# Column sums of the first block: turned after other units, copied in column halves, used behind two units

## What was changed

VectorE turns the sums of block 0 after unit 15, where it did so after unit 17. The copies of the sums are split between ScalarE and GpSimd by 32-row half of the features instead of by column half, and each engine reports after every column half; a round waits for the second column half only in the middle. Round 0 stands behind two units of block 1 instead of five, round 1 behind nine instead of twelve, and round 2 behind all 20 instead of behind 20 and two of block 2. The PSUM groups are dealt anew: blocks 1 and 2 both in the lower one, the rounds of block 0 all in the upper one. Three small constants are no longer written by GpSimd at the start, but on the branch for surviving edges.

```diff
         def banks_of_block(c):
-            return c % 2 == 0
+            return c == 0 or c >= 3 and c % 2 == 1

         def upper_banks(g):
             c = place_of_round(g)[0]
             if c == NB - 1:
-                return banks_of_block(NB - 2) == (g != LAST)
-            return banks_of_block(c) == (c == NB - 2 or g < ROUNDS_AT[c + 1] - 1)
+                return banks_of_block(c) == (g == LAST)
+            return banks_of_block(c + 1) == (0 < c < NB - 2 and g == ROUNDS_AT[c + 1] - 1)
+
+        def products_in_banks(g):
+            c = place_of_round(g)[0]
+            return max(b for b in range(min(c + 2, NB)) if banks_of_block(b) == upper_banks(g)) + 1
...
         # GpSimd; ScalarE has the same with f = 0
             def keep_cols(c):
-                for f in range(2):
+                for h in range(2):
                     for a in range(QUADS):
-                        kept = nc.gpsimd.tensor_copy(spread_to(c, a, 1, f), spread_from(c, 1, f))
-                kept.then_inc(cols_kept_pool, 1)
+                        kept = nc.gpsimd.tensor_copy(spread_to(c, a, h, 1), spread_from(c, h, 1))
+                    kept.then_inc(cols_kept_pool, 1)
...
         # VectorE
-            for v in range(7, UPB[0] - 2):
+            for v in range(7, UPB[0] - 4):
                 turn_unit(v)
             turn_half(0)
-            for v in range(UPB[0] - 2, UPB[0]):
+            for v in range(UPB[0] - 4, UPB[0]):
                 turn_unit(v)
-            for v in range(UNIT_FIRST[1], UNIT_FIRST[1] + 5):
-                turn_unit(v)
+            turn_unit(UNIT_FIRST[1])
             add_round(0)
             make_gamma_and_beta()
-            for v in range(UNIT_FIRST[1] + 5, UNIT_FIRST[1] + 12):
+            for v in range(UNIT_FIRST[1] + 1, UNIT_FIRST[1] + 9):
                 turn_unit(v)
             add_round(1)
-            for v in range(UNIT_FIRST[1] + 12, UNIT_FIRST[1] + 18):
+            for v in range(UNIT_FIRST[1] + 9, UNIT_FIRST[1] + 16):
                 turn_unit(v)
             turn_half(1)
-            for v in range(UNIT_FIRST[1] + 18, UNIT_FIRST[2] + AHEAD):
+            for v in range(UNIT_FIRST[1] + 16, UNIT_FIRST[2]):
                 turn_unit(v)
             add_round(2)
...
         # TensorE, multiply_unit
                 if i == 0 and c >= 2:
-                    pe.wait_ge(halves_turned_b, c - 1)
+                    pe.wait_ge(halves_turned_b, c)
...
         # TensorE, multiply_round
-                if first == 0:
-                    pe.wait_ge(cols_kept_act, c + 1)
-                    pe.wait_ge(cols_kept_pool, c + 1)
-                pe.wait_ge(halves_turned_b, c + 1 if banks_of_block(c) == upper_banks(g) else min(c + 2, NB))
+                pe.wait_ge(halves_turned_b, products_in_banks(g))
...
                 for b in range(kb):
+                    if first == 0 and b % (kb // 2) == 0:
+                        pe.wait_ge(cols_kept_act, 2 * c + 1 + b // (kb // 2))
+                        pe.wait_ge(cols_kept_pool, 2 * c + 1 + b // (kb // 2))
...
         # TensorE, order
-            for v in range(UNIT_FIRST[1], UNIT_FIRST[1] + 5):
+            for v in range(UNIT_FIRST[1], UNIT_FIRST[1] + 2):
                 multiply_unit(v)
             multiply_round(0)
-            for v in range(UNIT_FIRST[1] + 5, UNIT_FIRST[1] + 12):
+            for v in range(UNIT_FIRST[1] + 2, UNIT_FIRST[1] + 9):
                 multiply_unit(v)
             multiply_round(1)
...
-            for v in range(UNIT_FIRST[1] + 12, UNIT_FIRST[2] + AHEAD):
+            for v in range(UNIT_FIRST[1] + 9, UNIT_FIRST[2]):
                 multiply_unit(v)
             multiply_round(2)
```

More of the change, by code:

```diff
@@ L58, in adjacency_layers_kernel @@
     assert ORDER[LATE] == (NB - 2,) + PARTS[NB - 2][-1]
-    AHEAD = 2
     WARM = 256
@@ L160, in adjacency_layers_kernel @@
         minus_half = sb("minus_half", [P, GT])
-        inv_d = sb("inv_d", [P, TPG])
-        neg_inv_d = sb("neg_inv_d", [P, TPG])
-        eps_tile = sb("eps_tile", [P, TPG])
         piece_at = [N * i for i in range(4)] + [ln_at + N * i for i in range(4)]
@@ L202, in adjacency_layers_kernel @@
         diagonal = carve(P)
+        inv_d, neg_inv_d, eps_tile = carve(TPG), carve(TPG), carve(TPG)
         node_a, node_b, node_c = carve(T), carve(T), carve(T)
@@ L1004, in message_pool @@
             pool.wait_ge(gate, (ROUNDS * STAGES + 1) * SHARERS)
+            for tile, value in ((inv_d, 1.0 / D), (neg_inv_d, -1.0 / D), (eps_tile, LN_EPS)):
+                nc.gpsimd.memset(tile[:, :], value).then_inc(cleared, 1)
+            pool.wait_ge(cleared, 6)
             with pool.Fori(0, GROUPS) as g:
@@ L1052, in _ @@
         def _(pool):
-            for tile, value in ((ident, 0.0), (center, 0.0), (minus_half, -0.5), (inv_d, 1.0 / D),
-                                (neg_inv_d, -1.0 / D), (eps_tile, LN_EPS)):
+            for tile, value in ((ident, 0.0), (center, 0.0), (minus_half, -0.5)):
                 nc.gpsimd.memset(tile[:, :], value).then_inc(cleared, 1)
-            pool.wait_ge(cleared, 6)
+            pool.wait_ge(cleared, 3)
             nc.gpsimd.affine_select(out=ident[:, :], in_=ident[:, :], compare_op=ALU.not_equal, fill=1.0,
@@ L1084, in _ @@
                 keep_cols(c)
-            pool.wait_ge(cols_kept_pool, NB)
+            pool.wait_ge(cols_kept_pool, 2 * NB)
             pool.wait_ge(x_summed, 1)
@@ L1154, in keep_cols @@
                     act.wait_ge(round_done, ROUNDS_AT[c - 1])
-                for f in range(2):
+                for h in range(2):
                     for a in range(QUADS):
-                        kept = act.copy(spread_to(c, a, 0, f), spread_from(c, 0, f))
-                kept.then_inc(cols_kept_act, 1)
+                        kept = act.copy(spread_to(c, a, h, 0), spread_from(c, h, 0))
+                    kept.then_inc(cols_kept_act, 1)
             for k in range(LGROUPS - 1):
@@ L1265, in turn_half @@
                 if c:
-                    dve.wait_ge(cols_kept_act, c)
-                    dve.wait_ge(cols_kept_pool, c)
+                    dve.wait_ge(cols_kept_act, 2 * c)
+                    dve.wait_ge(cols_kept_pool, 2 * c)
                 w = WIDTHS[c] // 2
@@ L1317, in _ @@
                 first = UNIT_FIRST[c + 1]
-                for v in range(first + AHEAD if c == 1 else first, first + 13):
+                for v in range(first, first + 13):
                     turn_unit(v)
@@ L1457, in multiply_unit @@
                 if i == 0 and c >= 2:
-                    pe.wait_ge(halves_turned_b, c - 1)
+                    pe.wait_ge(halves_turned_b, c)
                     same = before_in_banks(ROUNDS_AT[c - 1], banks_of_block(c))
-                    pe.wait_ge(round_added, same[-1] + 1)
+                    if same:
+                        pe.wait_ge(round_added, same[-1] + 1)
                 for k in range(ut):
@@ L1472, in multiply_round @@
                 pe.wait_ge(unit_turned, units_of(c, first, nt).stop)
-                if first == 0:
-                    pe.wait_ge(cols_kept_act, c + 1)
-                    pe.wait_ge(cols_kept_pool, c + 1)
-                pe.wait_ge(halves_turned_b, c + 1 if banks_of_block(c) == upper_banks(g) else min(c + 2, NB))
-                if g == 2:
+                pe.wait_ge(halves_turned_b, products_in_banks(g))
+                if g == before_in_banks(NR, False)[0]:
                     pe.wait_ge(center_kept, 1)
@@ L1541, in _ @@
                 first = UNIT_FIRST[c + 1]
-                for v in range(first + AHEAD if c == 1 else first, first + 16):
+                for v in range(first, first + 16):
                     multiply_unit(v)
```

## The computation

```python
# x: 5120 x 64, adj: 5120 x 5120, all float32
e   = concat(par_u[0]*par_u[1]*(diag_u[:, None]*x[:2048] @ W_u) + x[:2048],
             par_i[0]*par_i[1]*(diag_i[:, None]*x[2048:] @ W_i) + x[2048:])
h   = adj @ (adj.T @ e)
out = (h - mean(h)) * rsqrt(var(h) + 1e-5) * gamma + beta + x
x   = layernorm(x + out)
# second layer: a pruned graph layer on x; with these inputs no edge survives
# the pruning and its message is zero, so the kernel takes it on a branch
x   = layernorm(x + layer(x, adj))
```

## Baseline

| | before |
|---|---|
| median of 3 runs | 397.51 us (397.47 to 397.99) |
| profiled execution, its own time | 398.1 us |
| span of the profiled execution | 396.2 us |
| TensorE matmul busy | 379.4 us, 96% |
| VectorE busy | 316.6 us, 80% |
| ScalarE busy | 268.6 us, 68% |
| GpSimd busy | 63.9 us, 16% |
| HBM read | 107.60 MB |
| granted TensorE clock, mean | 0.991 |

### Profiler output for the unedited kernel

How to read it: one execution, slowest core, us unless ns; L and a number is a source line. 1 busy time by engine, 2 the same in 40 slices (tenths; PEclk the granted TensorE clock), 3 DMA queues, 4 the chain that set the end, 5 groups by cost and what they waited for, 6 DMA issues and landing times.

```text
span 396.2 us, 13302 instructions
## 1 busy us (share of the span) xinstructions
PE 379.4 (96%) x5762; PEld 220.5 (56%) x5762; DVE 316.6 (80%) x305; ACT 268.6 (68%) x519; POOL 63.9 (16%) x125
## 2 busy tenths in 40 slices
PE   8987999999999999999999999999999999999980
PEld 7643556465456546545654664565466456555770
DVE  1699799797879869797976989697698869795674
ACT  3597995896968668587857858685876778501143
POOL 2000300300200300030030003003000300277375
PEclk9999999999999999999999999999999999999996
DMA  7999999994798789679877957996895799300012
GB/s 284 387 387 379 387 386 385 322 381 158 266 378 302 261 283 392 216 274 391 317 262 260 392 203 275 392 345 215 290 387 192 274 393 376 144 3 2 24 35 85
DMA packets 56991, 109.83 MB, mean 277 GB/s; under 512 B 3808, under 2 KB 4576, under 8 KB 56928
## 3 DMA queue, kind: packets, MB, share of 16 engines
q1 hardware_dynamic: 56640, 108.84, 76.1%
q10 hardware_dynamic: 288, 0.09, 0.1%
HBM read 107.60 MB, written 1.31 MB: 275 GB/s over the span
## 4 chain that ended last, share of the span: by engine, by line
PE 86%; SPq 8%; DMA 3%; DVE 1%; POOL 1%; issue 1%; POOLq 0%; ACT 0%
PE quad L1485 45%; PE quad L1465 39%; SPq L1028 6%; DMA pooled<-in_adj 3%; PE quad L1500 2%; SPq L1019 1%; DVE pooled L1280 1%; POOL pooled L1107 1%; SPq L1014 1%; POOLq L98 0%; POOL pooled L1102 0%; SPq L1020 0%; DVE pooled L1333 0%; DVE pooled L1373 0%; ACT pooled L1178 0%
## 5 line engine op out<-in xcount | busy, mean ns | idle before, releaser
L1260 DVE STREAM_TRANSPOSE pooled<-pooled 128x1024 f32<-128x1024 f32 x200 | 229.8, 1208 | 8.0 <-ACT scratch L1148 8.0
L1148 ACT ACTIVATE scratch<-pooled 128x1024 bf16<-128x1024 f32 x200 | 210.0, 1051 | 37.3 <-DMA pooled<-in_adj 35.4
L1465 PE MATMUL quad<-pooled,rows_in 128*64 128x256 f32 x1600 | 180.7, 381 | 4.0 <-DMA pooled<-in_adj 3.9
L1485 PE MATMUL quad<-pooled,col_sum 32*64 32x320 f32 (+4 forms) x3968 | 177.5, 507 | 0.6 <-issue 0.2
L1465 PEld LDWEIGHTS quad<-pooled,rows_in 128*64 128x64 f32 x1600 | 111.8, 137 | 74.5 <-issue 12.5
L1485 PEld LDWEIGHTS quad<-pooled,col_sum 32*64 32x64 f32 x3968 | 88.0, 132 | 82.8 <-issue 63.7
L1280 DVE TENSOR_TENSOR pooled<-pooled,quad 128x1280 f32<-128x1280 f32 (+5 forms) x29 | 52.4, 1808 | 42.9 <-PE quad L1485 42.9
L1079 POOL COPY col_sum<-col_half 32x256 f32<-32x256 f32 x80 | 31.6, 394 | 312.4 <-DVE col_half L1269 309.5
L1157 ACT COPY col_sum<-col_half 32x256 f32<-32x256 f32 x80 | 32.3, 403 | 41.3 <-DVE col_half L1269 40.5
L1148 ACT ACTIVATION_READ_ACCUMULATOR scratch<-pooled 128x1 f32 x200 | 37.4, 187 | 0.0
L1178 ACT ACTIVATE pooled<-quad 128x256 f32<-128x256 f32 (+2 forms) x7 | 3.3, 476 | 23.4 <-PE quad L1500 23.4
(11 more groups left out here) (48 smaller groups left out, 62.8 us busy)
## 6 DMA issues: line engine op xcount, KB each, us to landing
pooled<-in_adj SPq DMA_DIRECT2D x200, 512.0 KB, 9.3
pooled<-in_x SPq DMA_DIRECT2D x5, 256.0 KB, 3.9
pooled<-in_x SPq DMA_DIRECT2D x1, 768.0 KB, 5.2
pooled<-in_x SPq DMA_DIRECT2D x1, 512.0 KB, 3.7
out<-pooled SPq DMA_DIRECT2D x2, 256.0 KB, 2.6
out<-pooled SPq DMA_DIRECT2D x2, 192.0 KB, 2.8
out<-pooled SPq DMA_DIRECT2D x3, 128.0 KB, 2.1
pooled<-in_w_ui ACTq DMA_DIRECT2D x1, 64.0 KB, 3.3
```

What stands on the lines that cost most here:

```text
L1148: nc.scalar.activation(scratch[v % 2][:, :], slots[slot_of(v)], ACT.Square, accum_out=square_sum[:, v:v + 1]).then_inc(unit_scanned, 1)
L1260: nc.vector.transpose(tiles, tiles).then_inc(unit_turned, 1)
L1465: mm = pe.matmul(block_bank(c)[half(h), 0:w // 2], rows_in[:, t, :], slots[slot_of(v)][:, at:at + w // 2], start=(t == 0), stop=(t == T - 1))
L1485: mm = pe.matmul(round_banks(g)[a][half(b % 2), 0:w].rearrange("p (t r) -> p t r", r=32), col_sum[c % 2][quadrant(a), b, :], to[quadrant(a ...
```

## On the chip

Run time stayed within half a per cent, down by 0.37%.

| | before | after |
|---|---|---|
| median, 20 runs each | 397.96 us | 396.26 us |
| ratio of the runs, 95% interval | | 0.9963 (0.9952 to 0.9974) |
| profiled execution, its own time | 398.1 us | 397.39 us |
| span of the profiled execution | 396.2 us | 395.5 us |
| TensorE matmul busy | 379.4 us | 379.0 us |

The kernel is faster by 0.37%, about 1.5 us of 397.96, with 1.0 to 1.9 us as the interval; the two medians lie 1.7 us apart. One of the 20 executions of the changed kernel took 449.64 us at a granted clock of 0.848 and is left out of the ratio, though not of the median in the table. The profiled execution of the changed kernel is one of its slower ones (397.39 us beside a median of 396.26), so its trace must be read with care: it shows the gain, and then a loss that a second trace does not have.

A forecast was written before the change was run, and what follows sets the result against it. Adjacency transfers were taken to set the pace before round 0, with TensorE waiting 3.9 us. Round 0 and three units ending at 47.2 instead of 48.58 us saved 1.4, taken as 1.3, giving 396.2 us, range 395.6 to 396.9.

The forecast's parts named there:

- The sums turned and copied in time: Before round 0: block 0's sums turned by 38.0 us, first half copied near 39.8, round 0 from 39.95 to 44.5.
- The size of the gain: Round 0 and three units behind it: done at 47.2 instead of 48.58 us, saving 1.4, taken as 1.3 for small waits.
- The rest moves little: Everything outside round 0's new place: no gain or loss counted; later banks mirrored, copies in halves gating no later round.
- The banks: Blocks 1 and 2 sharing a bank: no wait, block 1's sums turned near 67.5 us, block 2 starting near 74.5.
- The way to the other side: Before round 0: turning stays behind transposes until 39.8 us, TensorE idles, kernel takes 397.8 us; slower had chance 0.04.
- What is won reaches the end: From the first round on: TensorE never short of work, so what is won before it should reach the end.

## Review

### Why the prediction was right, and what it sized too small

**The main cause.** Until 43 us TensorE multiplies units faster (0.87 us each when they are at hand) than they arrive (one in about 1.36 us), and in the kernel before it waits in front of each of the last 14, for 3.9 us in all. The change puts round 0, the first of three groups of products with the column sums of the first block, 4.57 us of work that needs no new transfer, three units sooner into that time: behind two units of the second block instead of five. While it runs the units pile up, and three of them then take 2.6 us instead of 4.1. Round 0 started at 39.90 instead of 44.01, and by the time of the same work TensorE was 1.5 us ahead: 4.11 us (44.01 - 39.90) less the 2.6 us of the three units, which it now multiplies behind the round. A second trace of the changed kernel has three waits for units fewer than before (11 instead of 14), the three in front of these units. With only rounds 0 and 1 put back behind five and twelve units, the kernel took 397.33 us beside 396.27 us for the full change on the same chip and 398.24 us for the kernel before: 1.06 us of 1.97 us went with the places of the rounds. A late start of round 0 costs its full length: with a wait for both halves of the copied sums the kernel took 398.10 us, and with the sums turned after unit 17 it took 398.73 us, so either delay alone used up the whole gain.

**The sums turned and copied in time.** The prediction had the turning end at 38.0 us, the first half copied near 39.8, round 0 from 39.95 to 44.5. The trace has 37.92, 39.77, and 39.90 to 44.47. Early turning and copies in halves are what lets TensorE use the earlier place; by themselves they bring little. With rounds 0 and 1 left in their old places, round 0 started at once behind its unit, where it had been 0.10 us behind, and took 4.49 us instead of 4.57. There is hardly any spare in the new place: in one trace the fourth copy ended 0.03 us after the unit before the round and the round started 0.13 us after that; in a second trace the unit itself was last, at 39.94.

**The size of the gain.** The prediction took 1.4 us from round 0 and rounded it down to 1.3 us for small waits. Measured were 1.5 us (1.0 to 1.9 us), and 1.79 us at the start of round 3 in the trace. The one small wait was 0.16 us before round 0, where the kernel before had a gap of 0.10 us. That 396.2 us was forecast and 396.26 us measured is in part luck. The forecast started from 397.51 us, the median of 3 runs; 20 runs put the kernel before at 397.96 us. From there a gain of 1.3 us would have given 396.7 us: the starting value was about as much too low as the gain was too small.

**"The rest moves little": the step that was too small.** The sum took nothing from anything but round 0. Round 2, the last of block 0, used to stand behind two units of block 2 and to wait until the column sums of block 1 were turned out of the same banks. The kernel before, VectorE's timeline and then the chain of waits:

```profile
69.81 0.41 DVE L1269 STREAM_TRANSPOSE col_half<-quad 128x256 f32<-128x256 f32 x1
```

```profile
70.12 0.20 issue
70.32 7.13 PE quad L1485 x128
```

The turning ended at 70.22, and TensorE had stood since 70.12. The chain names no releaser here; that the round waits for this turning stands in the kernel. In its new place the round starts right behind the last unit of block 1: the wait of 0.20 us is gone, and the round itself takes 7.05 us instead of 7.13 us. That is 0.28 us that the sum did not have. Together with the 1.5 us it makes the 1.79 us at round 3. With rounds 0 and 1 put back, where this part remains, round 3 still started 0.70 us sooner than before: 0.28 us of that is round 2, 0.35 us an earlier round 0, mostly because the transfers ran 0.26 us ahead in that execution, and the rest a shorter round 0 (4.49 instead of 4.57 us). In the medians that kernel was 0.91 us below the kernel before, with 0.3 to 1.2 us as the interval. So these other parts are worth at least about 0.3 us; what more they brought, and which of them, stays open, as none was run alone. The shorter start of GpSimd shows no effect that stands out: the second unit of block 1 started at 38.78 us before, at 38.66 and 38.86 in the two traces of the changed kernel, and at 38.53 to 38.57 in the three kernels with one part put back.

**The banks.** Blocks 1 and 2 now share a bank, and the prediction saw no wait: block 1's sums turned near 67.5 us, block 2 starting near 74.5. They were turned at 66.92 and block 2 started at 73.92; 6.6 us lie between.

**The way to the other side.** The prediction priced the case that the sums are turned as late as before at 397.8 us, 0.3 us above the kernel before (its own times, 48.8 and 48.58 us, give 0.2), with the turning done at 39.8 and half the copies at 41.5. With the turning put back alone it began at 39.76 and was over at 40.2, half the copies were done at about 42.0, round 0 ran from 42.16 to 46.73, and the time was 0.5 us above the kernel before (398.73 against 398.24 us; the interval reaches from none to 0.35%). The mechanism was right; the start of the turning (39.76 us) had been taken for its end, and the start of the copies 0.14 us after it was left out.

**What busy time does not show.** TensorE's matmul busy time went from 379.4 to 379.0 us, by 0.4 us, and its share stayed at 96%, while the kernel gained 1.5 us. Part of what was won was never idle time on the page: a unit that waits for its data is drawn with 1.08 us, and one in a row takes 0.87 us. For the three units moved behind round 0 that is 0.6 us, beside 0.8 us of waits (3.9 us before, 3.1 in the second trace of the changed kernel). The Trainium skill (Perfetto Trace Analysis, section Identifying the Most-Contended Engine) states that matmul busy share is not a good measure of how close a kernel is to roofline, since pipelined matmuls look smaller in the trace. The 1.08 and 0.87 us of one and the same unit agree. The Trainium skill (Perfetto Trace Analysis, section Optimization Strategy) states that a kernel may gain by interleaving stages where the most-contended engine changes over time. Here work of the TensorE-bound stage went into the transfer-bound one, and the gain of 1.5 us agrees.

**What is won reaches the end.** The prediction held that TensorE is never short of units behind the first round, so that nothing is given back. The first trace of the changed kernel did give back: its span is only 0.7 us shorter than that of the kernel before (395.5 and 396.2 us). It lost 0.4 and 0.8 us in blocks 3 and 4, where TensorE waited for units; in block 3 one of them had landed 1.35 us later than in a second trace of the same kernel. The second trace has no such wait, a span of 394.5 us, and 396.27 us of its own, which is the median on that chip; there the 1.8 us won by 88 us were still there at 158 us. So the step held in the typical execution and not in every one.

### What to carry to other kernels

Where an engine is fed more slowly at first than later, look for work that needs no new data and put it as early as its own inputs allow: each unit it is moved past saves the unit's arrival interval less its time when it is at hand, here 1.36 - 0.87, about 0.5 us. Move the producers of those inputs with it, and let the consumer start on a part of them; otherwise the engine only changes what it waits for, and the kernel can end up slower than with the late place (398.73 us with the round early and its sums late, 397.33 us with the round left late). Before a small loss in one trace is explained, compare that execution's own time with the median, and take a second trace.

### What the runs showed of the hardware

The landing of a 512 KB unit varied by 1.35 us between two executions of the same kernel (111.61 and 110.26 us by ScalarE's scans), and the units behind it did not catch up: eight units later the distance was still 1.28 us (122.41 and 121.13), as they came one in about 1.35 us, 512 KB in that time being 388 GB/s. The sixteenth unit of block 3 had 1.0 us to spare in the second trace, so a delay of that size reached TensorE.
